# GpSimd makes the low parts of three x operands in two instructions of 128x512 each in place of one of 128x1024

## The chip, the cores and the metric

The kernel runs on one core of one Trainium2 chip. Its time is the device time of one execution in microseconds, the median of several. The engines are TensorE (PE; its weight loads are PEld), VectorE (DVE), ScalarE (ACT), GpSimd (POOL) and SyncE (SP), which only issues DMAs here.

## What is computed

There are 8 examples of 512 x 2048 values (float32), each with an adapter number and a length.

```python
w = weight[adapter_ids]                                  # (8, 2048, 2048)
x = x + jnp.einsum('bsi,boi->bso', x, w)
mask = (jnp.arange(T)[None, :] < length[:, None])
y = jnp.einsum('bet,bt->be', x, mask) / length[:, None]
yc = conv1d(y, conv_w, taps=5, same padding)
x = x + x * sigmoid(yc)[:, :, None]
```

Nearly all the work is the product of x with each example's 2048 x 2048 weight.

## The kernel before

**Products.** An example is done in two pairs of column chunks (512 columns each), n = 0 to 15, so examples 0 to 7 have an even pair (p = 0) and an odd one. In a pair half of the contraction is done plainly ("C" units) and half by a scheme of seven products of half-size blocks (P1 to P7, "P" units) in place of eight. Each pair has 22 units of 128x1024 weights in the order of ORDER: C0 (4), P2, P1, P5 (2 each), C1,0, P6 (2), C1,1, P3, P7 (2 each), C1,2, C1,3, P4 (2).

**High and low parts.** A float32 operand is split into a high part, rounded to the type of TensorE's fast mode (fp32r), and a low part, the difference. TensorE takes x_hi*w_hi, x_lo*w_hi (L897, L899 in plain units, L933, L935 in products) and then x_hi*w_lo (L906, L941).

**Who does what for a unit.** ScalarE rounds the weights into ring_hi (L644; the ring has 3 places, so a cast waits until TensorE has used the unit three before it). The low part, ring_lo, is made from that by VectorE for P1 and P5 (L433) and by GpSimd for all other units (L842), GpSimd in two instructions of 128x512. VectorE also transposes every raw weight piece (L350), makes the differences t1 to t4 of weight blocks for P5, P6, P7, P4 (L438) and adds finished sums from PSUM into x1 (L466). Each engine's order is written out by hand.

**The x operands.** They are made once an example, in its even pair, and used in both. ScalarE casts the high part of each (L650 for the plain ones, L654 for P1 to P7). VectorE makes the low parts of the plain ones (L392), of P5, P6, P3 and P7 (L399), and the sums and differences of x blocks (L410). GpSimd makes those of P2, P1 and P4, here called x2, x1 and x4, in lo_x (L849). Its order in an even pair is: four plain units, x2, P2's first unit, x1, P2's second unit, x4, and then the other units' low parts.

**Who waits for L849.** lo_x counts up x_lo_pool by one at its end. TensorE waits for it before the first unit of P2, P1 and P4; ScalarE's round_x5 waits for x1 (the cast overwrites x1's source area), round_x6 for x4; VectorE's lo_x5 waits for x2. After P5's high part is cast, VectorE makes x5 (L399), then P1's low part (L433), t1 (L438), P1's second low part, t1's second half, P5's low part, t2, and so on, then adds sums, makes x6 (L399) and t3 (L438, two instructions), and adds the sum g11 (L466). ScalarE then takes a row sum, the casts of x3 and x7, some scalings of the example before with a store, and the cast for P3's first unit.

Of the kernel before, what the change touches and what calls it, by code (L numbers as in the profile page):

```python
# [5 lines left out]
ALU = mybir.AluOpType  # L6
ACT = mybir.ActivationFunctionType
AX_X = mybir.AxisListType.X
F32 = mybir.dt.float32
# [7 lines left out]
ROWS = 512  # L17
# [44 lines left out]
def lora_gate_program(nc, x, adapter_ids, lengths, weight, conv_w, out):  # L62
# [43 lines left out]
    def unit(n, u):  # L106
        return UNITS * n + UNIT[u]
# [14 lines left out]
    def x_his(b, what):  # L122
        return len(X_HI) * b + X_HI.index(what) + 1
# [4 lines left out]
    def x_los_dve(b, what):  # L128
        return len(X_LO_DVE) * b + X_LO_DVE.index(what) + 1
# [14 lines left out]
    with ExitStack() as ctx:  # L144
# [3 lines left out]
        def sem(name):  # L148
            return ctx.enter_context(nc.semaphore(name))
# [45 lines left out]
        x_lo_pool = sem("x_lo_pool")  # L195
# [16 lines left out]
        def area32(a):  # L212
            return xs32[:, a].rearrange("p j r -> p (j r)")

        def area(a):
            return xs[:, a].rearrange("p j r -> p (j r)")
# [14 lines left out]
        def unit_source(u):  # L231
            if u[0] == "C":
                return wcl[:, 2 * u[2]:2 * u[2] + 2, :].rearrange("p k o -> p (k o)")
            return wblk_half(SLOT_OF[u[1]], u[2])
# [592 lines left out]
        @block.gpsimd  # L827
        def _(pool):
            distance = x1[:, 0, PAIR_COLS:PAIR_COLS + 3 * P].rearrange("p (n m) -> p n m", n=3)
            for n, shift in enumerate((0, -P, P)):  # L830
                last = nc.gpsimd.iota(distance[:, n, :], pattern=[[-1, P]], base=shift + PAD,
                                      channel_multiplier=1, allow_small_or_imprecise_dtypes=True)
            last.then_inc(iota_ready, 1)
            nc.gpsimd.iota(column[:, :], pattern=[[1, ROWS]], base=0, channel_multiplier=0,
                           allow_small_or_imprecise_dtypes=True).then_inc(iota_ready, 1)

            def lo_w(n, u):
                g = unit(n, u)
                pool.wait_ge(hi_ready, g + 1)
                for k in range(2):  # L840
                    half = slice(k * ROWS, (k + 1) * ROWS)
                    last = nc.gpsimd.tensor_tensor(ring_lo[:, g % RING, half], unit_source(u)[:, half],  # L842
                                                   ring_hi[:, g % RING, half].bitcast(F32), ALU.subtract)
                last.then_inc(lo_pool, 1)

            def lo_x(b, r, source):
                hi, lo = AREA[r]
                pool.wait_ge(x_hi_ready, x_his(b, ("P", r)))
                nc.gpsimd.tensor_tensor(area(lo), area32(source), area(hi).bitcast(F32),  # L849
                                        ALU.subtract).then_inc(x_lo_pool, 1)  # L850

            for n in range(N):
                b, p = n // PAIRS, n % PAIRS
                for u in range(4):
                    lo_w(n, ("C", 0, u))
                if p == 0:

                    pool.wait_ge(x_lo_dve, x_los_dve(b, ("u", 1)))
                    lo_x(b, 2, A12)
                lo_w(n, ("P", 2, 0))  # L860
                if p == 0:
                    pool.wait_ge(x_lo_dve, x_los_dve(b, ("u", 3)))
                    lo_x(b, 1, A11)
                lo_w(n, ("P", 2, 1))
                if p == 0:
                    lo_x(b, 4, A22)
                lo_w(n, ("C", 1, 0))
                lo_w(n, ("P", 6, 0))
                lo_w(n, ("P", 6, 1))
                lo_w(n, ("C", 1, 1))  # L870
                lo_w(n, ("P", 3, 0))
                lo_w(n, ("P", 3, 1))
                lo_w(n, ("P", 7, 0))
                lo_w(n, ("P", 7, 1))
                lo_w(n, ("C", 1, 2))
                lo_w(n, ("C", 1, 3))
                lo_w(n, ("P", 4, 0))
                lo_w(n, ("P", 4, 1))
# [132 lines left out]
```

## Time and profile before

| | us |
|---|---|
| median of 3 runs | 1400.16 (1399.78 to 1401.22) |
| profiled execution | 1397.45 |
| its span | 1395.6 |
| mean granted clock of TensorE | 0.99 of full speed |

Busy shares of the span: TensorE 95%, its weight loads 78%, VectorE 76%, GpSimd 66%, ScalarE 42%. A row of the timeline is: start in us, length in us, engine, line, operation, out<-in, shapes, count of merged instructions, and in brackets the idle time of the engine before it with what ended it. A length includes time in which a started instruction is held up. Idle time of TensorE is what the span is made longer by; idle time of another engine matters where its work ends in such a wait.

### The profile page before, as it was taken

How to read it: one execution, taken by the hardware profiler on the slowest of the kernel's cores; microseconds unless marked ns; L12 is line 12 of the kernel's file. 1: busy time of each engine (PE TensorE's matmuls, PEld its weight loads, DVE VectorE, ACT ScalarE, POOL GpSimd, SP SyncE). 2: the span in 40 equal slices, each digit the busy share in tenths (PEclk: the TensorE clock that was granted, in tenths of full speed). 3: DMA queues.
4: the chain of work that ended last, by engine and by line, in shares of the span. 5: the costliest groups of instructions: out<-in, count | busy, mean ns of one | idle time of the engine just before them, and what ended most of it. 6: DMA issues, size and time to landing. Idle time of an engine off the chain costs nothing.

```text
span 1395.6 us, 18319 instructions
## 1 busy us (share of the span) xinstructions
PE 1326.7 (95%) x5808; PEld 1087.3 (78%) x5808; DVE 1058.0 (76%) x859; ACT 592.8 (42%) x714; POOL 920.6 (66%) x608
## 2 busy tenths in 40 slices
PE   2899799999999999999999999999999999999994
PEld 2787588788887888878887788878888788887883
DVE  6996799758896498866988669975789749896542
ACT  2343246533454344533355324553336434454333
POOL 3585386865868477773876848776586856867481
PEclk9999899999999999999999999999999999999997
DMA  9814896792877747885667848679297783788203
GB/s 273 201 40 135 167 211 203 207 207 66 194 232 202 170 108 170 236 212 121 157 178 211 216 84 208 187 209 207 69 209 204 206 193 83 176 234 211 52 0 121
DMA packets 202115, 236.15 MB, mean 169 GB/s; under 512 B 21794, under 2 KB 185634, under 8 KB 202018
## 3 DMA queue, kind: packets, MB, share of 16 engines
q1 hardware_dynamic: 188994, 197.74, 60.0%
q10 hardware_dynamic: 13024, 37.24, 6.9%
q8 instruction: 46, 0.75, 0.2%
q14 instruction: 51, 0.42, 0.1%
HBM read 201.33 MB, written 33.55 MB: 168 GB/s over the span
## 4 chain that ended last, share of the span: by engine, by line
PE 49%; POOL 17%; DVE 12%; ACT 6%; issue 5%; DMA 2%; SPq 1%; ACTq 0%; DVEq 0%; POOLq 0%
POOL ring_lo L842 15%; PE psum L906 10%; PE psum L897 10%; PE psum L899 10%; PE psum L941 7%; PE psum L933 6%; PE psum L935 6%; DVE wblk L438 4%; DVE ring_lo L433 3%; POOL xs L849 2%; DVE xs L399 2%; ACT x L716 2%; DVE x L466 2%; ACT ring_hi L644 2%; ACT xs L654 1%
## 5 line engine op out<-in xcount | busy, mean ns | idle before, releaser
L842 POOL TENSOR_TENSOR ring_lo<-wblk,ring_hi 128x512 fp32r<-128x512 f32 x320 | 494.7, 1574 | 146.6 <-ACT ring_hi L644 146.5
L842 POOL TENSOR_TENSOR ring_lo<-wcl,ring_hi 128x512 fp32r<-128x512 f32 x256 | 360.7, 1436 | 300.9 <-ACT ring_hi L644 300.9
L897 PE MATMUL psum<-ring_hi,xc_hi 128*128 128x512 f32 x1024 | 400.5, 391 | 26.4 <-DVE xc_lo L392 25.3
L644 ACT CAST ring_hi<-wblk 128x1024 fp32r<-128x1024 f32 x224 | 234.9, 1054 | 428.5 <-PE psum L906 209.4
L899 PE MATMUL psum<-ring_hi,xc_lo 128*128 128x512 f32 x1024 | 399.5, 390 | 0.0
L933 PE MATMUL psum<-ring_hi,xs 128*128 128x512 f32 x896 | 350.9, 392 | 4.1 <-DVE xs L399 3.9
L935 PE MATMUL psum<-ring_hi,xs 128*128 128x512 f32 x896 | 349.9, 391 | 0.0
L941 PE MATMUL psum<-ring_lo,xs 128*128 128x512 f32 x896 | 243.7, 394 | 19.2 <-POOL ring_lo L842 9.9
L906 PE MATMUL psum<-ring_lo,xc_hi 128*128 128x512 f32 x1024 | 255.6, 389 | 0.3 <-POOL ring_lo L842 0.3
L466 DVE TENSOR_TENSOR x<-psum,x 128x1024 f32<-128x1024 f32 x144 | 172.1, 1213 | 99.8 <-PE psum L941 55.1
L897 PEld LDWEIGHTS psum<-ring_hi,xc_hi 128*128 128x128 f32 x1024 | 192.9, 188 | 66.8 <-ACT ring_hi L644 26.7
L644 ACT CAST ring_hi<-wcl 128x1024 fp32r<-128x1024 f32 x128 | 134.5, 1052 | 256.2 <-PE psum L906 128.7
L438 DVE TENSOR_TENSOR wblk<-wblk 128x1024 f32<-128x1024 f32 x128 | 207.0, 1632 | 40.7 <-POOL ring_lo L842 36.7
L899 PEld LDWEIGHTS psum<-ring_hi,xc_lo 128*128 128x128 f32 x1024 | 192.9, 188 | 40.0
L906 PEld LDWEIGHTS psum<-ring_lo,xc_hi 128*128 128x128 f32 x1024 | 192.1, 188 | 40.6 <-POOL ring_lo L842 0.7
L941 PEld LDWEIGHTS psum<-ring_lo,xs 128*128 128x128 f32 x896 | 166.6, 188 | 63.6 <-POOL ring_lo L842 20.5
L933 PEld LDWEIGHTS psum<-ring_hi,xs 128*128 128x128 f32 x896 | 169.1, 189 | 42.0 <-issue 4.3
L935 PEld LDWEIGHTS psum<-ring_hi,xs 128*128 128x128 f32 x896 | 169.0, 189 | 35.3
L350 DVE STREAM_TRANSPOSE wcl<-raw 128x1024 f32<-128x1024 f32 x128 | 148.6, 1214 | 50.0 <-POOL ring_lo L842 43.4
L350 DVE STREAM_TRANSPOSE wblk<-raw 128x1024 f32<-128x1024 f32 x128 | 148.3, 1212 | 14.0 <-DMA raw<-weight 13.3
L433 DVE TENSOR_TENSOR ring_lo<-wblk,ring_hi 128x1024 fp32r<-128x1024 f32 x64 | 94.2, 1472 | 69.0 <-ACT ring_hi L644 69.0
L701 ACT ACTIVATE junk<-x 128x512 bf16<-128x512 f32 x96 | 60.5, 631 | 50.2 <-DVE x L466 47.2
(44 smaller groups left out, 580.6 us busy)
## 6 DMA issues: line engine op xcount, KB each, us to landing
raw<-weight SPq DMA_DIRECT2D x1012, 128.0 KB, 3.9
x<-x SPq DMA_DIRECT2D x32, 1024.0 KB, 5.8
out<-x ACTq DMA_DIRECT2D x32, 1024.0 KB, 4.2
raw<-x SPq DMA_DIRECT2D x240, 128.0 KB, 4.2
raw<-x ACTq DMA_DIRECT2D x16, 128.0 KB, 6.5
raw<-weight ACTq DMA_DIRECT2D x12, 128.0 KB, 6.0
ids<-adapter_ids SPq DMA_DIRECT2D x1, 0.0 KB
len_i<-lengths ACTq DMA_DIRECT2D x1, 4.0 KB, 6.7
```

Of the source, the lines that this page charges most:

```text
L350: nc.vector.transpose(to.rearrange("p t (c b) -> p t c b", b=BLK), raw[s % RAWS][:, :, :].rearrange("p c (t i) -> p t c i", i=BLK)).then_i ...
L433: nc.vector.tensor_tensor(ring_lo[:, g % RING, :], unit_source(u), ring_hi[:, g % RING, :].bitcast(F32), ALU.subtract).then_inc(lo_dve, 1)
L438: nc.vector.tensor_tensor(wblk_half(to, v), wblk_half(a, v), wblk_half(c, v), ALU.subtract).then_inc(t_made, 1)
L466: nc.vector.tensor_tensor(part_of, psum[:, acc], part_of, ALU.add).then_inc(acc_read, 1)
L644: nc.scalar.copy(ring_hi[:, g % RING, :], unit_source(u)).then_inc(hi_ready, 1)
L842: last = nc.gpsimd.tensor_tensor(ring_lo[:, g % RING, half], unit_source(u)[:, half], ring_hi[:, g % RING, half].bitcast(F32), ALU.subtract)
L897: nc.tensor.matmul(acc, xc_hi[:, 2 * w + k, rows], hi, start=first(t) and k == 0, stop=False, skip_group_check=True)
L899: nc.tensor.matmul(acc, xc_lo[:, 2 * w + k, rows], hi, start=False, stop=False, skip_group_check=True)
L906: mm = nc.tensor.matmul(acc, xc_hi[:, 2 * w + k, rows], ring_lo[:, g % RING, k * ROWS:(k + 1) * ROWS], start=False, stop=last and k == 1, ...
L933: nc.tensor.matmul(psum[:, acc, h, :], xs[:, hi, 2 * v + j, rows], w_hi, start=first and v == 0 and j == 0, stop=False, skip_group_check=True)
L935: nc.tensor.matmul(psum[:, acc, h, :], xs[:, lo, 2 * v + j, rows], w_hi, start=False, stop=False, skip_group_check=True)
L941: mm = nc.tensor.matmul(psum[:, acc, h, :], xs[:, hi, 2 * v + j, rows], ring_lo[:, g % RING, j * ROWS:(j + 1) * ROWS], start=False, stop=v ...
```

## The change

lo_x of GpSimd makes its 128x1024 low part in two halves of 512 columns each, one behind the other, and the semaphore is counted up by the second. The same values are computed. VectorE's and ScalarE's parts stay as they are.

```diff
--- before.py
+++ after.py
@@ -846,8 +846,11 @@
             def lo_x(b, r, source):
                 hi, lo = AREA[r]
                 pool.wait_ge(x_hi_ready, x_his(b, ("P", r)))
-                nc.gpsimd.tensor_tensor(area(lo), area32(source), area(hi).bitcast(F32),
-                                        ALU.subtract).then_inc(x_lo_pool, 1)
+                for k in range(2):
+                    half = slice(k * ROWS, (k + 1) * ROWS)
+                    last = nc.gpsimd.tensor_tensor(area(lo)[:, half], area32(source)[:, half],
+                                                   area(hi)[:, half].bitcast(F32), ALU.subtract)
+                last.then_inc(x_lo_pool, 1)
 
             for n in range(N):
                 b, p = n // PAIRS, n % PAIRS
```

## Rows read from the trace of the kernel before

**Rows 1.** The page's first part: busy time, share, instructions of each engine.

```profile
PE 1326.7 (95%) x5808; PEld 1087.3 (78%) x5808; DVE 1058.0 (76%) x859; ACT 592.8 (42%) x714; POOL 920.6 (66%) x608
```

**Rows 2.** Waits of TensorE: line, who released it, us in total, times, longest.

```profile
PE psum L941 <- POOL ring_lo L842: 9.9, 25, 0.5
...
PE psum L933 <- DVE xs L399: 3.9, 1, 3.9
```

**Rows 3.** Timeline of PE, examples 3 and 5: start us, us, what, [idle before].

```profile
602.75 0.50 PE L941 MATMUL psum<-ring_lo,xs 128*128 128x512 f32 x1 [0.34 <-POOL ring_lo L842]
...
606.22 0.50 PE L941 MATMUL psum<-ring_lo,xs 128*128 128x512 f32 x1 [0.46 <-POOL ring_lo L842]
...
933.20 0.50 PE L941 MATMUL psum<-ring_lo,xs 128*128 128x512 f32 x1 [0.50 <-POOL ring_lo L842]
```

**Rows 4.** Chain of waits, x2 of examples 2, 3, 5, 6: start us, us, what.

```profile
386.14 2.35 POOL xs L849
...
551.95 2.35 POOL xs L849
...
884.72 2.35 POOL xs L849
...
1051.68 2.35 POOL xs L849
```

**Rows 5.** Timeline of GpSimd (POOL), example 3.

```profile
549.39 2.56 POOL L842 TENSOR_TENSOR ring_lo<-wcl,ring_hi 128x512 fp32r<-128x512 f32 x2 [0.94 <-ACT ring_hi L644]
...
551.90 2.40 POOL L849 TENSOR_TENSOR xs<-xs 128x1024 fp32r<-128x1024 f32 x1
...
558.54 2.92 POOL L842 TENSOR_TENSOR ring_lo<-wblk,ring_hi 128x512 fp32r<-128x512 f32 x2 [4.24 <-ACT ring_hi L644]
...
561.43 2.42 POOL L849 TENSOR_TENSOR xs<-xs 128x1024 fp32r<-128x1024 f32 x1
...
563.81 2.55 POOL L842 TENSOR_TENSOR ring_lo<-wblk,ring_hi 128x512 fp32r<-128x512 f32 x2
...
566.31 3.40 POOL L849 TENSOR_TENSOR xs<-xs 128x1024 fp32r<-128x1024 f32 x1
...
577.79 2.74 POOL L842 TENSOR_TENSOR ring_lo<-wcl,ring_hi 128x512 fp32r<-128x512 f32 x2 [8.09 <-ACT ring_hi L644]
```

**Rows 6.** Timeline of VectorE (DVE), example 3.

```profile
553.98 1.40 DVE L392 TENSOR_TENSOR xc_lo<-xs,xc_hi 128x1024 fp32r<-128x1024 f32 x1
...
565.12 2.32 DVE L399 TENSOR_TENSOR xs<-xs 128x1024 fp32r<-128x1024 f32 x1 [1.55 <-ACT xs L654]
...
567.36 3.42 DVE L433 TENSOR_TENSOR ring_lo<-wblk,ring_hi 128x1024 fp32r<-128x1024 f32 x1
...
570.89 1.23 DVE L438 TENSOR_TENSOR wblk<-wblk 128x1024 f32<-128x1024 f32 x1
...
572.03 1.22 DVE L433 TENSOR_TENSOR ring_lo<-wblk,ring_hi 128x1024 fp32r<-128x1024 f32 x1
```

**Rows 7.** Timeline of ScalarE (ACT), example 3.

```profile
563.94 1.05 ACT L654 CAST xs<-xs 128x1024 fp32r<-128x1024 f32 x1 [1.49 <-POOL xs L849]
```

**Rows 8.** Groups of instructions of GpSimd: line, names, shapes, count, busy us, mean ns.

```profile
L849 POOL TENSOR_TENSOR xs<-xs 128x1024 fp32r<-128x1024 f32 x24 | 67.5, 2813 | 0.0
```

**Rows 9.** Timeline of VectorE, example 3, later: t3 in two halves.

```profile
583.87 4.55 DVE L438 TENSOR_TENSOR wblk<-wblk 128x1024 f32<-128x1024 f32 x2
```

**Rows 10.** Timeline of GpSimd, VectorE and PE in example 0.

```profile
51.14 3.39 POOL L849 TENSOR_TENSOR xs<-xs 128x1024 fp32r<-128x1024 f32 x1
...
52.37 3.24 DVE L438 TENSOR_TENSOR wblk<-wblk 128x1024 f32<-128x1024 f32 x1
...
64.02 0.77 PE L933 MATMUL psum<-ring_hi,xs 128*128 128x512 f32 x1 [3.93 <-DVE xs L399]
```

**Rows 11.** Timeline of VectorE, x6 in example 3 and in example 5.

```profile
582.74 1.22 DVE L399 TENSOR_TENSOR xs<-xs 128x1024 fp32r<-128x1024 f32 x1
...
915.51 2.36 DVE L399 TENSOR_TENSOR xs<-xs 128x1024 fp32r<-128x1024 f32 x1
```

## The prediction

> **What bounds the kernel now.** I read four views in this order. The page's first part says TensorE is busy for 95% of the span at an almost full clock [rows 1], so time can only come from its remaining gaps. The waits of TensorE name them [rows 2]: 25 waits on a low part of the weights that GpSimd makes (L842), 9.9 us together, none longer than 0.5 us; and single waits in the first example (examples are counted from 0, so this is example 0), 3.9 us of them on VectorE's L399. TensorE's timeline shows where the 25 lie. In the even pair of an example the products P3 and P7 wait: in example 3 two units (602.75 and 606.22), in example 5 already the unit ahead of them, P3's first, at 933.20 [rows 3]. So once per example a chain of other engines arrives a little later than TensorE, and TensorE slips by what it is late. What it loses there is made up nowhere, because it has no spare time elsewhere.
>
> The chain of waits says which work that is. It begins at GpSimd's x2 (L849), and its starts give the period of an example [rows 4]: 386.14 to 551.95 is 165.81 us, 884.72 to 1051.68 is 166.96 us. Between there it runs: x2 on GpSimd (551.90), VectorE's L392 and three L410, GpSimd's low part of P2 (558.54, its first half held till then), x1 on GpSimd (561.43), ScalarE's cast of x5 (563.94), VectorE's x5 (565.12), then VectorE without a pause: P1's low part, t1, P1's, t1, and so on to x6, t3 and the addition of the first product, from which ScalarE and at last GpSimd's P3 hang [rows 5 to 7]. The profile thus says that this change, though it touches 24 of GpSimd's 608 instructions (67.5 us busy [rows 8] of 920.6 [rows 1]), touches the chain that sets TensorE's slip.
>
> **The change part by part.** For each of 8 examples x2, x1 and x4 become two instructions of 128x512 each; nothing is moved, the semaphore comes with the second half, no wait is added, and no DMA or queue of SP or ScalarE is touched.
>
> *x2 and x1, alone on the port.* One 128x1024 from its start to the next start takes 563.81 - 561.43 = 2.38 us; two 128x512 take 551.90 - 549.39 = 2.51, or 566.31 - 563.81 = 2.50 us [rows 5]. So a split costs 0.13 us where nothing holds GpSimd up. I read spacing, not duration, because a duration on GpSimd runs on past the next start: 561.43 + 2.42 ends 0.04 after its follower has begun. The Trainium skill (GPSIMD Engine Reference, section Elementwise) gives GpSimd 2.6 cycles an element at 1.2 GHz and 4497 ns for 2048 float32 elements; from these I estimate 4.50 - 2048 x 2.17 ns = 0.06 us of fixed cost an instruction, and with 0.06 a split the whole sum below would be near 0.6 us. The trace doesn't agree (2.51 against 2.38 is 0.13), and the measurement decides.
>
> x2 sits before L392, which starts at 553.98 and takes 1.40, where VectorE's same kind of instruction takes 1.22 unhindered: it is already held until x2 ends [rows 6]. So x2's 0.13 goes into L392, into the three L410 behind it, and into P2's low part, which waits for the last of these (its start is 558.54, and its two halves take 2.92 in place of 2.5 [rows 5]). x1's 0.13 goes into P2's second low part and into ScalarE's cast of x5 [rows 7], which started 0.1 after x1 ended, and so into VectorE's x5. Both lie on the chain: 2 x 0.13 = 0.26 us an example.
>
> *x4, against VectorE.* Here the trace shows the two engines in turns. x4 takes 3.40 and not 2.38 [rows 5], since VectorE's x5 runs until 567.4; VectorE's P1 low part takes 3.42 and not 1.22 (the same line at 572.03), since x4 then has the port until 569.7 [rows 6]. So x4 costs VectorE 3.42 - 1.22 = 2.20 us. With halves, turns are taken in between: while both engines have work queued they alternate, as when t3 runs against weight halves: two VectorE instructions take 4.55 together [rows 9], 2.27 each, so each half costs VectorE 2.27 - 1.14 = 1.13 us (1.14 is the spacing 572.03 - 570.89). Two halves are 2.26, 0.06 more than the whole. What moves is the order: x5, half, P1 low, half, t1. P1's low part is done at about 569.7 in place of 570.8, but TensorE wasn't waiting for it even at 570.8 (its waits in example 3 are those on L842 [rows 3]), and t1 waits behind the second half till about 570.8, where it started at 570.89 anyway [rows 6]. It saves only the 0.11 us semaphore gap between P1's low part and t1, which the half now fills. Net 0.06 - 0.11 = -0.05 us, between -0.11 and +0.13 (the price of a split alone). VectorE's stream is continuous, so its length is its own work plus GpSimd's turns, whatever their order; that is why the earlier P1 buys nothing. x4 itself ends 1.1 us later; nobody wants it soon, and GpSimd idles 8.09 us behind it [rows 5].
>
> *Example 0.* The same stream is there, with x1 and x4 both in turns. x4's 3.39 at 51.14 and VectorE's 3.24 for t1 at 52.37 are one such pair, and the stream ends in x5, for which TensorE waits 3.9 us until 64.02 [rows 10]. x2, x1 and x4 add between 0 (all in turns) and 3 x 0.13 = 0.39 there; working the turns through, VectorE's second P1 low part ends near 57.0 in place of 56.74. I take 0.26.
>
> *Sum.* Seven later examples x (0.26 - 0.05) = 1.5, and 0.26 in the first: +1.7 us. Bounds: 0 where all is absorbed, 7 x 0.39 + 0.39 = 3.1 us where x4's split is a plain cost. The profiled execution took 1397.45 us (1395.6 of span and 1.85 around it), 2.7 below the median of 1400.16. It becomes 1399.2, and the median 1401.9 us.
>
> **Rivals.** *A race on the port, lost more often (slower).* In the even pair, VectorE's x6 and a GpSimd half of P6 want the port at the same moment, both just after a turn and 1.1 us of other work. In example 3 x6 gets it and takes 1.22; in example 5 GpSimd does, and x6 takes 2.36 [rows 11]. The difference, 1.14, is just the difference of the periods, 166.96 - 165.81 = 1.15 us [rows 4]. The chain and the timelines show the short form in examples 2 and 3 and the long one in 1, 4, 5, 6 and 7, as in these two rows. The change alters what stands ahead of that meeting by a tenth of a microsecond. If examples 2 and 3 lose as well, 2 x 1.15 = 2.3 comes on top of 1.7: +4.0, 1404.2 us. It decides from the point where one more of the two is lost (+2.9, just over the bound). For it: five of seven are lost already, so loss is the commoner. Against it: the two contenders are locked to each other by a turn just before (t2 and a half), and a shift of both alike leaves the race as it is; and the slower unprofiled runs (by 2.7 us, about two losses) may hold no wins to lose.
>
> *The race is won more often (faster).* Each example that turns gives back 1.15. All five: 1.7 - 5.75 = -4.0, 1396.1 us. It takes four turned to be outside the bound (1.7 - 4.6 = -2.9).
>
> *Shorter holds let VectorE through (faster).* If t1 got the port ahead of x4's second half, and that half then fell into a pause of VectorE, VectorE's stream would be 1.1 us shorter in each example: 7 x (0.26 - 1.1) = -5.9 and 0.3 for the first, 1394.6 us. The Trainium skill (SBUF — State Buffer, section on the two separate sides) says that who starts first has the shared pair for the whole instruction, which would make half-size instructions a gain for whoever waits. The trace agrees on the hold (3.42 against 1.22), and it speaks against the gain: there is no pause up to x6 in which the second half could hide, and strict turns [rows 9] put it ahead of t1.
>
> *It does nothing.* ScalarE's or TensorE's own pace absorbs the 0.26: +0, 1400.2. Against it: the waits of each example [rows 3] say the chain is late, not early.
>
> **How the numbers follow.** A measurement of this kernel can tell about 0.2%, 2.8 us. Chances: the forecast (between +0.5 and +2.8) 0.48; nothing 0.12; race lost, or the full 3.1 us, 0.24; race won 0.11; VectorE through 0.05. So within 0.2%: 0.60, slower 0.24, faster 0.16. The predicted time is 1401.9 us. The range runs from 1396.5 (most of the won race inside) to 1404.6 (all of the lost one).
>
> **What would show it.** Right: pairs of 1.25 us halves at x2 and x1; P1's low part near 2.3 in place of 3.42, t1 at 1.23 to 1.3 with no earlier start; the same 25 or so TensorE waits, the first of an example 0.2 longer; periods of 166.0 or 167.2. Wrong: t1 earlier by more than 0.5 us against x1; periods shorter than 165.8; other counts of 1.22 and 2.36 at x6; a wait of TensorE on L897, or on the x parts, that there was not.

## The result, and the profile after

| | before | after |
|---|---|---|
| median | 1400.66 us (6 runs, 1399.78 to 1401.22) | 1393.08 us (6 runs, 1391.09 to 1393.69) |
| profiled execution | 1397.45 | 1391.09 |
| its span | 1395.6 | 1389.3 |
| ratio | | 0.9944 (0.9932 to 0.9956) |

The changed kernel is faster by 0.56%, 7.6 us. The forecast was 1.7 us slower (1401.9 us), in a range from 1396.5 to 1404.6. Two lines of the file became five, so L849 is now L851, and TensorE's L897, L906, L933, L941 are L900, L909, L936, L944.

The page's first part after the change, to be held against [rows 1]:

```profile
PE 1323.9 (95%) x5808; PEld 1088.4 (78%) x5808; DVE 1051.9 (76%) x859; ACT 593.6 (43%) x714; POOL 932.4 (67%) x632
```

GpSimd is busy for longer (932.4 against 920.6), in 24 instructions more, and the kernel is faster all the same.

The waits of TensorE after the change; the first answers to the first of [rows 2] (9.9 us, 25 times):

```profile
PE psum L944 <- POOL ring_lo L842: 6.7, 19, 0.5
PE psum L936 <- DVE xs L399: 4.0, 1, 4.0
```

Six of the 25 waits are gone. Which examples got shorter, the starts of x2 in the chain of waits show, as in [rows 4], here of examples 2, 3, 5 and 6:

```profile
384.85 2.49 POOL xs L851 x2
...
550.66 2.49 POOL xs L851 x2
...
881.78 2.48 POOL xs L851 x2
...
1047.61 2.49 POOL xs L851 x2
```

Example 2 took 165.81 us both before and after. Example 5 took 166.96 and now takes 165.83. So the gain is in the examples that used to be long, and it has the size of the 1.15 us that the prediction had put down to one meeting of VectorE's x6 and GpSimd's half of P6.

GpSimd's timeline of example 3, after, which answers to [rows 5]:

```profile
550.61 1.30 POOL L851 TENSOR_TENSOR xs<-xs 128x512 fp32r<-128x512 f32 x1
...
557.25 3.05 POOL L842 TENSOR_TENSOR ring_lo<-wblk,ring_hi 128x512 fp32r<-128x512 f32 x2 [4.11 <-ACT ring_hi L644]
...
560.26 2.56 POOL L851 TENSOR_TENSOR xs<-xs 128x512 fp32r<-128x512 f32 x2
562.76 2.56 POOL L842 TENSOR_TENSOR ring_lo<-wblk,ring_hi 128x512 fp32r<-128x512 f32 x2
565.28 4.52 POOL L851 TENSOR_TENSOR xs<-xs 128x512 fp32r<-128x512 f32 x2
```

VectorE's timeline of example 3, after, which answers to [rows 6]:

```profile
564.09 2.32 DVE L399 TENSOR_TENSOR xs<-xs 128x1024 fp32r<-128x1024 f32 x1 [1.67 <-ACT xs L654]
566.33 2.32 DVE L433 TENSOR_TENSOR ring_lo<-wblk,ring_hi 128x1024 fp32r<-128x1024 f32 x1
568.75 2.13 DVE L438 TENSOR_TENSOR wblk<-wblk 128x1024 f32<-128x1024 f32 x1
570.80 1.21 DVE L433 TENSOR_TENSOR ring_lo<-wblk,ring_hi 128x1024 fp32r<-128x1024 f32 x1
```

Here the reader is to see that the turns are those of the prediction. x1 takes 562.76 - 560.26 = 2.50 in place of 2.38. P1's low part is done after 2.32 and not 3.42; t1 then takes 2.13 and not 1.23, since x4's second half has its turn first. (t1's start on record is earlier than before, 8.49 us behind that of x1 and not 9.46, but it is held up from there: it ends 10.62 us behind x1's start, before 10.69.) Counted from the start of x2 (550.61 now, 551.90 before), P1's second low part starts at 20.19 us, and before at 20.13: the stream of both engines is 0.06 us later.

What that 0.06 did stands 10 us further on. GpSimd's half in the profile before, first in example 3 (won by x6), then in example 5 (lost), and VectorE's two instructions ahead of x6 in example 3, t2 and the addition of the sum e1:

```profile
582.73 2.37 POOL L842 TENSOR_TENSOR ring_lo<-wblk,ring_hi 128x512 fp32r<-128x512 f32 x1
...
915.50 1.29 POOL L842 TENSOR_TENSOR ring_lo<-wblk,ring_hi 128x512 fp32r<-128x512 f32 x1
...
580.29 1.32 DVE L438 TENSOR_TENSOR wblk<-wblk 128x1024 f32<-128x1024 f32 x1
581.60 1.23 DVE L466 TENSOR_TENSOR x<-psum,x 128x1024 f32<-128x1024 f32 x1
```

By these rows GpSimd was 0.01 us ahead of x6 (582.74, 915.51, [rows 11]) both times. It was held up once (2.37) and went through once (1.29, and x6 took 2.36). Example 2, the other one that x6 won, has GpSimd's half 0.01 us behind it (416.94 against 416.93); in the five lost ones the half is 0.01 to 0.02 ahead. Example 3 after the change:

```profile
579.06 1.32 DVE L438 TENSOR_TENSOR wblk<-wblk 128x1024 f32<-128x1024 f32 x1
580.31 1.23 DVE L466 TENSOR_TENSOR x<-psum,x 128x1024 f32<-128x1024 f32 x1
581.45 1.22 DVE L399 TENSOR_TENSOR xs<-xs 128x1024 fp32r<-128x1024 f32 x1
...
581.51 2.31 POOL L842 TENSOR_TENSOR ring_lo<-wblk,ring_hi 128x512 fp32r<-128x512 f32 x1
```

Now x6 is 0.06 ahead of GpSimd's half (0.03 to 0.06 in the seven), and in all seven later examples of this profile x6 takes 1.22. x6 itself is where it was: 30.84 us after x2, before and after. Only GpSimd's half has moved, from 30.83 to 30.90.

How a lost race reaches TensorE can be read in the kernel before, from ScalarE's cast for P3's first unit in example 3 and in example 5, and from TensorE in example 5:

```profile
595.55 1.05 ACT L644 CAST ring_hi<-wblk 128x1024 fp32r<-128x1024 f32 x1 [0.51 <-ACT x L716]
...
929.48 1.05 ACT L644 CAST ring_hi<-wblk 128x1024 fp32r<-128x1024 f32 x1 [0.51 <-ACT x L716]
...
936.66 1.21 PE L941 MATMUL psum<-ring_lo,xs 128*128 128x512 f32 x4 [0.41 <-POOL ring_lo L842]
```

The cast starts 43.65 us after x2 (551.90) where the race was won and 44.81 after it (884.67) where it was lost. TensorE's low products of P3's second unit start at 50.85 (602.75, [rows 3]) and at 51.99, so it is 1.14 us behind by then. The idle times that the rows name differ by half of that (0.50 + 0.41 against 0.34); the rest is spread over shorter gaps.

### The profile page after: what moved, and what is told of

Read it like the earlier page. It is cut to its first block, busy times and chain, and to the rows that moved or that the text cites. A ratio compares the mean times of both kernels' runs of the same rounds, so it can differ in the third digit from the quotient of the medians.

```text
span 1389.3 us, 18343 instructions
## 1 busy us (share of the span) xinstructions
PE 1323.9 (95%) x5808; PEld 1088.4 (78%) x5808; DVE 1051.9 (76%) x859; ACT 593.6 (43%) x714; POOL 932.4 (67%) x632
## 4 chain that ended last, share of the span: by engine, by line
PE 50%; POOL 17%; DVE 12%; ACT 5%; issue 5%; DMA 2%; SPq 1%; ACTq 0%; DVEq 0%; POOLq 0%
POOL ring_lo L842 15%; PE psum L909 10%; PE psum L900 10%; PE psum L902 10%; PE psum L944 8%; PE psum L936 6%; PE psum L938 6%; DVE wblk L438 4%; DVE ring_lo L433 3%; POOL xs L851 2%; ACT x L716 2%; DVE xs L399 2%; DVE x L466 2%; ACT xs L654 1%; ACT ring_hi L644 1%
## 5 line engine op out<-in xcount | busy, mean ns | idle before, releaser
L842 POOL TENSOR_TENSOR ring_lo<-wblk,ring_hi 128x512 fp32r<-128x512 f32 x320 | 498.6, 1586 | 139.3 <-ACT ring_hi L644 139.3
L842 POOL TENSOR_TENSOR ring_lo<-wcl,ring_hi 128x512 fp32r<-128x512 f32 x256 | 356.5, 1420 | 290.0 <-ACT ring_hi L644 290.0
L900 PE MATMUL psum<-ring_hi,xc_hi 128*128 128x512 f32 x1024 | 400.5, 391 | 25.7 <-DVE xc_lo L392 24.6
L936 PE MATMUL psum<-ring_hi,xs 128*128 128x512 f32 x896 | 350.3, 391 | 4.2 <-DVE xs L399 4.0
L944 PE MATMUL psum<-ring_lo,xs 128*128 128x512 f32 x896 | 242.9, 393 | 16.3 <-DVE ring_lo L433 9.6
L909 PE MATMUL psum<-ring_lo,xc_hi 128*128 128x512 f32 x1024 | 255.6, 389 | 0.2 <-POOL ring_lo L842 0.2
L466 DVE TENSOR_TENSOR x<-psum,x 128x1024 f32<-128x1024 f32 x144 | 172.2, 1214 | 98.7 <-PE psum L944 55.1
L900 PEld LDWEIGHTS psum<-ring_hi,xc_hi 128*128 128x128 f32 x1024 | 193.1, 189 | 66.0 <-ACT ring_hi L644 26.1
L438 DVE TENSOR_TENSOR wblk<-wblk 128x1024 f32<-128x1024 f32 x128 | 213.4, 1681 | 40.7 <-POOL ring_lo L842 36.8
L909 PEld LDWEIGHTS psum<-ring_lo,xc_hi 128*128 128x128 f32 x1024 | 192.1, 188 | 40.5 <-POOL ring_lo L842 0.7
L944 PEld LDWEIGHTS psum<-ring_lo,xs 128*128 128x128 f32 x896 | 167.1, 188 | 58.5 <-POOL ring_lo L842 14.7
L936 PEld LDWEIGHTS psum<-ring_hi,xs 128*128 128x128 f32 x896 | 169.1, 189 | 40.4 <-issue 4.4
L433 DVE TENSOR_TENSOR ring_lo<-wblk,ring_hi 128x1024 fp32r<-128x1024 f32 x64 | 87.6, 1369 | 70.2 <-ACT ring_hi L644 70.2
L350 DVE STREAM_TRANSPOSE xs<-raw 128x1024 f32<-128x1024 f32 x64 | 74.5, 1211 | 7.7 <-DMA raw<-x 7.7
```

Of the source, the lines that this page charges most:

```text
L350: nc.vector.transpose(to.rearrange("p t (c b) -> p t c b", b=BLK), raw[s % RAWS][:, :, :].rearrange("p c (t i) -> p t c i", i=BLK)).then_i ...
L433: nc.vector.tensor_tensor(ring_lo[:, g % RING, :], unit_source(u), ring_hi[:, g % RING, :].bitcast(F32), ALU.subtract).then_inc(lo_dve, 1)
L438: nc.vector.tensor_tensor(wblk_half(to, v), wblk_half(a, v), wblk_half(c, v), ALU.subtract).then_inc(t_made, 1)
L466: nc.vector.tensor_tensor(part_of, psum[:, acc], part_of, ALU.add).then_inc(acc_read, 1)
L900: nc.tensor.matmul(acc, xc_hi[:, 2 * w + k, rows], hi, start=first(t) and k == 0, stop=False, skip_group_check=True)
L909: mm = nc.tensor.matmul(acc, xc_hi[:, 2 * w + k, rows], ring_lo[:, g % RING, k * ROWS:(k + 1) * ROWS], start=False, stop=last and k == 1, ...
```

## Experiments

In the expectations "e1" is VectorE's addition of the sum e1 (add_e1, L466), which stands right before x6. Two theories are tested: *the race* (all of the gain is x6's turn) and *shorter holds* (P1's low part getting through between x4's halves is what helps). The kernel before ran beside each series of experiments, with medians of 1400.44 us (the first four) and 1401.31 us (the next four). The ratios are the record's estimates against it, not plain quotients of these medians. This table gathers what the timelines show: the distance from x2 of example 1 to x2 of example 7 (six periods), how many of the seven later examples have x6 held up, and the median time.

| kernel | six periods, us | x6 held up | median us |
|---|---|---|---|
| before, first profile | 999.47 | 5 of 7 | 1400.66 (this execution 1397.45) |
| before, second and third | 1001.81, 1001.89 | 7, 7 | 1400.63, 1399.94 (one run each) |
| after, first and second profile | 994.43, 995.01 | 0, 0 | 1393.08 |
| x4 alone split | 1000.57 | 7 | 1399.27 |
| x2 and x1 alone split | 996.06 | 0 | 1394.81 |
| pause before the half | 994.93 | 0 | 1392.56 |
| half waits for x6 | 988.57 | 0 | 1384.62 |
| after, and half waits for x6 | 988.67 | 0 | 1385.18 |
| before, x6 waits | 1009.21 | 7 | 1410.70 |
| after, x6 waits | 1008.96 | 7 | 1412.59 |
| half waits, t4 late | 986.65 | 0 | 1382.09 |

### One part of the change at a time

```diff
-                for k in range(2):
-                    half = slice(k * ROWS, (k + 1) * ROWS)
+                parts = 2 if r in (4,) else 1        # the other kernel: in (2, 1)
+                for k in range(parts):
+                    half = slice(k * 2 * ROWS // parts, (k + 1) * 2 * ROWS // parts)
```

x4 alone:

> Only x4 is made in two halves, x2 and x1 stay whole. Theory (the race of x6): the only thing that counts is who gets the port first behind e1, VectorE's x6 or the second half of P6's first unit on GpSimd. x6 is tied to TensorE (29.70 + 1.14 = 30.84 us after the start of x2, in both traces), and GpSimd's half stood at 30.83 before the change. With x4 alone split, VectorE's stream saves some 0.05 to 0.2 us and nothing adds to it, so GpSimd's half comes at 30.65 to 30.78, ahead of x6: the race is lost in all seven later examples, x6 takes 2.36 in each, and the time is that of before or up to 3 us more, 1400 to 1403. Rival (shorter holds): P1's low part gets the port between x4's halves, and this alone gives the gain: 1393 us.

Measured: 1399.27 us, ratio 0.9989 (0.9979 to 0.9998), 0.7 us under the range expected. VectorE's and GpSimd's timelines of example 3 in this kernel:

```profile
580.22 1.32 DVE L438 TENSOR_TENSOR wblk<-wblk 128x1024 f32<-128x1024 f32 x1
581.75 1.23 DVE L466 TENSOR_TENSOR x<-psum,x 128x1024 f32<-128x1024 f32 x1 [0.20 <-PE psum L945]
582.89 2.13 DVE L399 TENSOR_TENSOR xs<-xs 128x1024 fp32r<-128x1024 f32 x1
...
582.66 1.29 POOL L842 TENSOR_TENSOR ring_lo<-wblk,ring_hi 128x512 fp32r<-128x512 f32 x1
```

This is the row that the prediction lacked. With the stream 0.21 us earlier, VectorE's e1 stands idle for 0.20 us and waits for TensorE. So x6 hangs on TensorE's pace (30.84 us after x2 here too), GpSimd's half hangs on the stream, and it is now 0.23 us ahead: lost seven times of seven. P1's low part takes 2.31 us here, so the kernel has all of x4's shorter holds and next to nothing of the gain, which rules out that rival. What it does gain, 0.2 us a period (166.75 against 166.96), is that x6 is held up for 2.13 and not 2.36.

x2 and x1 alone:

> Only x2 and x1 are made in two halves, x4 stays whole. Theory (the race of x6): the stream comes 0.24 us later, GpSimd's half at some 31.07 after x2, x6 still 0.06 ahead of it because both shift alike; all seven races are won, x6 takes 1.22 in each; the chain may be 0.2 us longer in an example, so 1393 to 1395 us. Rival (shorter holds): without x4's halves nothing is gained, and the two splits cost 0.25 us an example: 1400 to 1402.5 us.

Measured: 1394.81 us, ratio 0.9962 (0.9951 to 0.9974). The stream is 0.26 us later (t2 starts 28.64 us after x2, before at 28.38), and e1 no longer waits for TensorE, so x6 is 0.18 later as well and still 0.07 ahead of GpSimd (timelines of VectorE and GpSimd, example 3):

```profile
583.28 1.21 DVE L399 TENSOR_TENSOR xs<-xs 128x1024 fp32r<-128x1024 f32 x1
...
583.35 2.29 POOL L842 TENSOR_TENSOR ring_lo<-wblk,ring_hi 128x512 fp32r<-128x512 f32 x1
```

All seven are won, and each period is 0.18 longer than after (166.00 against 165.82). So the two splits that cost time bring the gain, and the one that saves time takes them down to where they cost nothing: 0.26 - 0.21 = 0.05, about the 0.06 measured.

### The race alone, without any split

```diff
                 for k in range(2):
+                    if k == 1 and u == ("P", 6, 0) and n % PAIRS == 0:
+                        nc.gpsimd.memset(spare[:, :], 0.0)      # one value a partition
                     half = slice(k * ROWS, (k + 1) * ROWS)
```

> The kernel before, no split at all; GpSimd clears one value a partition (some 0.1 us) between the two halves of P6's first unit, in even pairs only. Theory (the race of x6): GpSimd asks for the port 0.05 to 0.1 us later, x6 goes first in all seven examples, and the whole gain is there: 1392 to 1395 us, x6 at 1.22. Rival (shorter holds, or anything else that the splits do): 1400 to 1401 us.

Measured: 1392.56 us, ratio 0.9938 (0.9921 to 0.9955), the same as the changed kernel. GpSimd's timeline of example 3, and x6 in VectorE's:

```profile
583.43 0.10 POOL L843 MEMSET spare<- 128x1 f32 x1
583.49 2.35 POOL L845 TENSOR_TENSOR ring_lo<-wblk,ring_hi 128x512 fp32r<-128x512 f32 x1
...
583.47 1.22 DVE L400 TENSOR_TENSOR xs<-xs 128x1024 fp32r<-128x1024 f32 x1
```

A useless instruction of 0.1 us, once an example, makes GpSimd ask 0.02 us after x6 (0.01 to 0.04 in the seven) and gives the whole 0.6%. This is the strongest evidence for the race.

The same by rule, GpSimd's half waiting for x6:

```diff
+                    if k == 1 and u == ("P", 6, 0) and n % PAIRS == 0:
+                        pool.wait_ge(x_lo_dve, x_los_dve(n // PAIRS, ("P", 6)))
```

> The kernel before, no split; the second half of P6's first unit on GpSimd waits until VectorE has made x6 (even pairs). Theory (the race of x6): the race is won by rule, x6 takes 1.22 in every later example; the half starts some 0.1 us later than where it won by itself, which can cost 0.1 us an example at t3: 1391 to 1394 us. Rival (the race is not the cause): the wait only holds GpSimd up, 1400 to 1402 us.

Measured: 1384.62 us, ratio 0.9891 (0.9874 to 0.9907), twice the gain and 6.4 us under the range expected. VectorE's and GpSimd's timelines show why:

```profile
579.11 1.22 DVE L399 TENSOR_TENSOR xs<-xs 128x1024 fp32r<-128x1024 f32 x1
580.25 1.22 DVE L438 TENSOR_TENSOR wblk<-wblk 128x1024 f32<-128x1024 f32 x1
...
580.41 2.20 POOL L844 TENSOR_TENSOR ring_lo<-wblk,ring_hi 128x512 fp32r<-128x512 f32 x1 [1.26 <-DVE xs L399]
```

By the time that GpSimd starts (580.41, 0.08 us after the end of x6), VectorE has already begun t3 (580.25), so it takes two turns in a row and t3's first half takes 1.22, not 2.31. A period is 164.76 us. TensorE's waits on GpSimd's L844 (L842 before) fall from 9.9 us in 25 to 1.5 us in 6.

### The race settled, with and without the splits

The wait of above in the changed kernel:

> The changed kernel with its splits, and the second half of P6's first unit waits for x6. Theory (the race of x6): with the race out of play the splits are worth what their own terms say, +0.26 for x2 and x1 and -0.21 for x4 in GpSimd's and VectorE's stream, and that 0.06 is hidden because VectorE's e1 waits for TensorE: the same as the unsplit kernel with this wait, 1384 to 1386 us, within 1 us of it. Rival (the splits help apart from the race): 1378 to 1382 us.

Measured: 1385.18 us, ratio 0.9889 (0.9872 to 0.9905), 0.56 from the unsplit kernel with the same wait, with overlapping runs (1384.74 to 1386.64 and 1383.96 to 1386.02). With the race out of play the three splits are worth nothing that can be measured.

The other way round, x6 made to lose, in the changed kernel and in the one before:

```diff
                 if p == 0:
+                    dve.wait_ge(lo_pool, pool_los(n, ("P", 6, 0)))
                     lo_x(b, 6, S2)
```

> The changed kernel with all its splits, but VectorE's x6 waits until both halves of P6's first unit are done: the race is lost by rule in all eight examples. Theory (the race of x6): the whole gain is gone, x6 starts some 1.3 us later than now, periods of 166.9 to 167.3 us, 1400 to 1403 us. Rival (the splits gain something else as well): between 1393 and 1398 us.

> The kernel before, no split, but VectorE's x6 waits until both halves of P6's first unit are done: lost by rule. Theory (the race of x6): the profiled run of before lost five of seven, so this is 2 x 1.15 us above it and near the median of before, which then lost nearly always: 1399 to 1403 us, periods near 167.1. Rival (the race is not the cause of the spread between the profiled and the other runs): the same, plus nothing to tell; a time under 1398 us would speak against the theory.

Measured: 1412.59 us (ratio 1.0084, 1.0067 to 1.0101) and 1410.70 us (1.0074, 1.0057 to 1.0091). They are 9.6 and 7.7 us above the ranges expected. The direction is the theory's and the rival of 1393 to 1398 us falls, but the size isn't: the edit takes more than one turn. VectorE's timeline of the second one, example 3:

```profile
590.05 2.29 DVE L399 TENSOR_TENSOR xs<-xs 128x1024 fp32r<-128x1024 f32 x1 [1.22 <-POOL ring_lo L843]
```

x6 idles 1.22 us for the first half and is then held up by the next one (2.29, of which 1.1 is the hold), as GpSimd again went on before the semaphore had arrived. So the four kinds of meeting make a ladder of periods: 164.76 (two turns won), 165.82 (one won), 166.96 (lost), 168.2 (lost twice), with steps of 1.06, 1.14 and 1.24 us. The splits don't change it: with them the forced loss is 168.25 too. The two medians are 1.9 us apart, but the profiled executions differ by nearly as much (1.73) ahead of the x2 of example 1 (223.19 us with the splits, 221.46 without), of which more below.

### Does the count of losses explain the time of an execution?

> The kernel before, unchanged, profiled once more. Theory (the race of x6): an execution's time counts its losses. The first profile had five losses of seven and took 1397.45 us. Six losses would take some 1398.6 and seven 1399.8, so this one's profile shows x6 at 2.36 in six or seven examples if it takes 1398.5 to 1401, with periods of 166.96 us for each lost one and 165.82 for each won one. Rival (the spread of the times is something else): the count of losses and the time don't go together.

> The kernel before, unchanged, a third profile, for the same count: time = 1391.7 us plus 1.15 for each example in which x6 takes 2.36, within 0.7 us, if the theory (the race of x6) is the whole of the spread; otherwise the count and the time differ by more.

Both lost all seven, with periods of 166.95 to 167.01 us, and took 1400.63 and 1399.94 us. The rule, 1391.7 + 7 x 1.15 = 1399.8, holds for the second within 0.2; the first misses by 0.9, more than the 0.7 that I allowed. The six periods are alike in both (1001.81 and 1001.89), so the 0.7 us between these two executions isn't the race. Nor is the upper part of the spread: seven losses give 1399.8 us, and executions of this kernel beside the experiments took up to 1402.69. The profile on which the prediction rested, with two wins, was the unusual one: its 1397.45 us is the shortest time on record for this kernel, the next is 1398.60. That the runs of the median lose nearly always is probable, but read from two profiles and not shown for each run.

The changed kernel once more:

> The changed kernel, unchanged, profiled once more. Theory (the race of x6): the 0.06 us by which x6 is now ahead holds in every execution, so x6 takes 1.22 in all seven later examples again, with periods of 165.8 us, and what differs between executions of it (1391.1 to 1393.7 us) lies in example 0, ahead of the x2 of example 1. Rival: 0.06 us is not always enough, and a time over 1392.5 us goes with one or two examples in which x6 takes 2.36.

It took 1393.58 us and won all seven, periods 165.80 to 165.90, so the rival falls: the time is over 1392.5 us without a loss. Against the first profile of the same kernel its x2 of example 1 starts 1.90 us later (220.84 against 218.94), so most of the 2.49 us between the two lies in example 0 and its odd pair. Another 0.6 is one period of the first profile, 165.25 us from example 4 to 5, the cause of which isn't shown.

What moves in example 0 goes with TensorE's clock. From 158 to 166 us the granted clock was 0.95 of full speed in the first profile of the changed kernel and 0.78 in the second, so TensorE was for longer at the lower of its two levels (half, 1.2 GHz). Just ahead of that, from 150 to 158 us, it had been busy for only 2.7 and 2.5 of 8 us. All thirteen profiles of this case fall in line:

| granted clock, 158 to 166 us | profiles | x2 of example 1 starts at, us |
|---|---|---|
| 0.94 to 0.99 | 6 | 218.55 to 219.36 |
| 0.87, 0.88 | 2 | 220.24, 220.06 |
| 0.77, 0.78 | 4 | 220.34 to 221.46 |
| 0.66 | 1 | 223.19 |

In the last two rows are the two kernels whose x6 was made to wait, in example 0 too, which adds to their figures. The kernel before and the changed one stand in the first row both (219.14 and 218.94), so this is no part of the gain between their first profiles. Why the clock comes back later in some executions isn't shown.

### A version that beats both

The half waits for x6, and VectorE's t4 of the even pair is made later:

```diff
-                dve.wait_ge(lo_pool, pool_los(n, ("P", 3, v)))
+                dve.wait_ge(lo_pool, pool_los(n, ("P", 3, v) if n % PAIRS else ("P", 7, 0)))
```

> The unsplit kernel with the second half of P6's first unit waiting for x6, and t4 (VectorE, even pairs) made only when GpSimd has the first unit of P7 done, so that it stays out of the way of P3 and P7. Theory: TensorE's last waits on GpSimd in the even pair (1.5 us together in the run without this) go, at most 1.5 us: 1383 to 1385 us. Rival (t4's turns were the larger part of TensorE's slip): under 1382 us. If the transposes behind t4 come too late for the next pair it is slower, 1386 to 1395 us.

Measured: 1382.09 us, ratio 0.9862 (0.9846 to 0.9879), the fastest of all, 1.4% under the kernel before. It lies between the two forecasts, 0.9 us under the theory's range and just over the rival's bound of 1382. Its periods are 164.44 us, 0.32 shorter than with the wait alone. That gain was expected from TensorE's waits on GpSimd, and these hardly changed (1.4 us, 6 times), so where the 0.32 comes from is not shown. The intervals of this kernel and of the one with the wait alone overlap slightly.

## Why the prediction was wrong

Held, by its own steps:
- *The chain and where TensorE slips.* Right: P3 and P7 of the even pair, and the chain from x2 to them.
- *x2 and x1, 0.26 us an example.* Right for VectorE's stream: 0.26 with these two alone, of which 0.18 reaches x6 and the period (166.00 against 165.82).
- *Turns at x4.* Right in form: P1's low part 2.32 in place of 3.42, and t1 behind the second half. Its size was too small: -0.05 was forecast, between -0.11 and +0.13, and some -0.2 measured. From the start of P1's low part to that of P1's second it took 572.03 - 567.36 = 4.67 us before and 570.80 - 566.33 = 4.47 after. Two readings in the sum mixed lengths with spacings, as two more of VectorE's rows of before, example 3, show:

```profile
573.36 1.23 DVE L438 TENSOR_TENSOR wblk<-wblk 128x1024 f32<-128x1024 f32 x1
...
588.34 1.21 DVE L466 TENSOR_TENSOR x<-psum,x 128x1024 f32<-128x1024 f32 x1
```

  From start to start the two instructions of t3 take 588.34 - 583.87 = 4.47 us, not 4.55, so a half costs VectorE 1.10 and not 1.13. And P1's low part followed by t1 takes 573.36 - 572.03 = 1.33 us where nothing holds them up, against the 1.14 of two that need no semaphore between them, so the pause that the half fills is worth 0.19 and not 0.11. With both, the sum gives 2.20 - 2.20 - 0.19 = -0.19 us.
- *The race of x6 and its price.* Right as a mechanism: 1.14 to 1.15 us a loss.

Failed:
- *"the two contenders are locked to each other by a turn just before (t2 and a half), and a shift of both alike leaves the race as it is".* This is the step that failed, and it turned the sign. The shift was not of both. x6 stands behind e1, and e1 waits for TensorE; GpSimd's half stands behind the stream. Any delay of the stream up to 0.06 us moves GpSimd alone. The hint was in the profile of before: t2 ends at 580.29 + 1.32 = 581.61 and e1 starts at 581.60, where instructions back to back overlap by 0.08 (after the change 579.06 + 1.32 against 580.31 is 0.07), so e1 had waited some 0.06 us; and the run with x4 alone names TensorE as what it waits for. I took the order of a race that was decided by 0.01 us for random, with a chance of 0.11 that it turned for the better. It followed from the sum I had made, a stream 0.21 us later, if only I had asked for each contender what it waits for. That the 0.06 us were enough was luck: the edit was not made for it.
- *The sum, +1.5 us for seven examples.* Of the 0.06 us that the stream is later nothing reaches x6, and x6's end is what the rest of the chain hangs on. The measured cost is nil: the examples that were won before (165.81, 165.84) take 165.81 and 165.87 after.
- *The base of the rival "won more often", 1396.1 us.* It counted five losses, of the one profile, where further profiles have seven, and added the 1.7; and the range, which ended at 1396.5, left even this figure out. Seven turned at 1.15 are 8.05, from 1400.16 some 1392.1; the measured time is 1393.08.
- *0.26 us in example 0.* TensorE's wait for x5 went from 3.93 to 3.97 us, 0.04, and up to the x2 of example 1 executions of one kernel differ by 1.90 us, so what the splits cost there can't be told.
- *Nothing, and "VectorE through".* The first fell with the result, the second with the turns at t1 and with x4 alone.
- *The signs.* Those of being right came at x2, x1 and P1's low part. Of those of being wrong, three came: x6 at 1.22 in seven examples, t1's recorded start 0.97 us earlier against x1, and one period of 165.25 us. The second is no gain, as t1 was held up from there.

## What to carry to other kernels

Where two engines ask for a shared port within some hundredths of a microsecond and the work behind it is critical, don't count the edit's own cost alone: ask of each contender what it waits for, and whether the edit moves both. Better still, give the order by a semaphore: here that is worth 1.1%, twice what the accident gave, while the edit itself is worth nothing. And look at a second profile before trusting how often such a race is won.

## What was not expected of the hardware

- Where the two starts on record are within some 0.01 us, they don't tell who goes first: x6 won with GpSimd's half 0.01 ahead (582.73 against 582.74) and lost with the two level (584.09 each, example 3 of the second profile of before). From 0.03 us on VectorE's side (all seven in both profiles of the changed kernel) and from 0.22 us on GpSimd's (seven of seven with x4 alone) the earlier one went first every time. In the kernel before, one and the same program won two of seven in one execution and none in two others.
- Two VectorE instructions in turns with two halves of GpSimd take 4.47 us from start to start, 2.24 for a turn of both, while alone they take 1.14 and 1.25. So a 128x512 half costs VectorE 1.10 in turns, against 1.25 alone, and two halves cost it no more than one whole (2.20 both).
- A wait on the other engine's instruction gave the one that signals two turns in a row, since it had its next instruction begun before the other restarted: x6 ended at 580.33, VectorE's t3 had started at 580.25 and GpSimd started at 580.41. That is worth 1.06 us a period where the order is right and costs 1.24 where it is wrong (168.2 against 166.96).
- When TensorE's clock comes back to full speed in the first example differs between executions of one kernel (0.95 and 0.78 of full speed from 158 to 166 us), and the x2 of example 1 came 1.90 us later with it.
